# Eight chunks of the query projection moved into the row-tile pass, with V's two halves sharing one PSUM bank

**Trace summary.** How to read it: one execution, slowest core, us unless ns; L and a number is a source line. 1 busy time by engine, 2 the same in 40 slices (tenths; PEclk the granted TensorE clock), 3 DMA queues, 4 the chain that set the end, 5 groups by cost and what they waited for, 6 DMA issues and landing times.

```text
span 976.1 us, 20015 instructions; the slowest of 8 cores (962.9 to 976.1 us)
## 1 busy us (share of the span) xinstructions
PE 847.5 (87%) x6382; PEld 363.0 (37%) x6382; DVE 397.3 (41%) x759; ACT 661.1 (68%) x736; POOL 384.7 (39%) x434
## 2 busy tenths in 40 slices
PE   4579995969989987879999999999989999999774
PEld 2345462424444443433333333333323333333232
DVE  5753110055556554033433243333334545545235
ACT  4641011224544544668999999999999999999932
POOL 3332200045555654385465646644432112212200
PEclk9999997988999999989999999999999999999987
DMA  6597506302544551044123215542241222132102
GB/s 218 156 166 90 22 33 184 75 23 65 132 148 142 163 172 45 2 109 100 46 57 89 74 48 98 124 115 67 73 132 34 82 93 98 66 107 84 72 22 87
DMA packets 40904, 90.59 MB, mean 93 GB/s; under 512 B 14563, under 2 KB 15331, under 8 KB 39782
## 3 DMA queue, kind: packets, MB, share of 16 engines
q1 hardware_dynamic: 24662, 77.75, 26.7%
q0 software_dynamic: 16144, 11.57, 8.8%
HBM read 82.63 MB, written 17.70 MB: 103 GB/s over the span
## 4 chain that ended last, share of the span: by engine, by line
PE 66%; issue 8%; DMA 7%; ACT 6%; DVE 6%; POOL 3%; DVEq 3%; SPq 1%; ACTq 0%; POOLq 0%
PE pP L724 14%; PE pP L1140 12%; PE pA L1124 4%; PE pP L1124 4%; PE pB L1124 4%; PE pA L929 4%; ACT xt L1681 3%; DMA xt<-x 3%; PE pP L864 3%; DVEq L1278 2%; PE pB L945 2%; PE pP L717 2%; PE pA L913 1%; PE pB L913 1%; PE pB L803 1%
## 5 line engine op out<-in xcount | busy, mean ns | idle before, releaser
L1681 ACT ACTIVATE xt<-pA 128x1024 bf16<-128x1024 f32 x171 | 180.8, 1057 | 9.3 <-PE pA L1124 8.5
L1681 ACT ACTIVATE xt<-pB 128x1024 bf16<-128x1024 f32 x171 | 180.6, 1056 | 6.8 <-PE pB L1124 6.2
L1681 ACT ACTIVATE xt<-pP 128x1024 bf16<-128x1024 f32 x170 | 179.5, 1056 | 6.4 <-PE pP L1124 5.7
L1140 PE MATMUL pP<-xt,act 128*64 128x512 bf16 x1024 | 161.3, 394 | 1.2 <-ACT xt L1681 1.2
L724 PE MATMUL pP<-fmA,Wb 128*64 128x512 bf16 x768 | 100.2, 381 | 7.6 <-issue 7.5
L502 POOL TENSOR_TENSOR rr<-rr,mhalf 128x16 f32<-128x16 f32 (+1 forms) x24 | 93.7, 3903 | 24.0 <-DVE graw L1409 15.2
L536 POOL TENSOR_TENSOR handle<-act 128x512 bf16<-128x512 bf16 x48 | 54.3, 1132 | 109.6 <-DVE act L1431 109.6
L1431 DVE TENSOR_SCALAR act<-pP,qkb 128x512 bf16<-128x512 f32 x48 | 36.0, 751 | 105.1 <-PE pP L724 105.1
L1124 PE MATMUL pB<-act,act 64*128 64x512 bf16 x342 | 66.5, 384 | 8.6 <-ACT xt L1681 5.6
L1140 PEld LDWEIGHTS pP<-xt,act 128*64 128x64 bf16 x1024 | 36.7, 108 | 96.8 <-issue 96.8
L1124 PE MATMUL pA<-act,act 64*128 64x512 bf16 x342 | 66.7, 385 | 6.8 <-ACT xt L1681 5.0
(11 more groups left out here) (201 smaller groups left out, 1274.6 us busy)
## 6 DMA issues: line engine op xcount, KB each, us to landing
xt<-x SPq DMA_DIRECT2D x32, 512.0 KB, 5.8
xb<-xt SPq DMA_DIRECT2D x16, 512.0 KB, 6.9
xt<-rn SPq DMA_DIRECT2D x16, 512.0 KB, 6.0
xt<-rn SPq DMA_DIRECT2D x32, 256.0 KB, 3.9
scf<-rn SPq DMA_DIRECT2D x64, 128.0 KB, 3.1
xt<-xb SPq DMA_DIRECT2D x12, 512.0 KB, 3.7
y<-xt SPq DMA_DIRECT2D x12, 512.0 KB, 2.7
act<-bWk SPq DMA_DIRECT2D x8, 512.0 KB, 4.8
```

The source lines that it names most:

```text
L1140: mm = t.matmul(pS[64 * a:64 * a + 64, :], act1[:, 1024 * sc + 128 * hp + 64 * a: 1024 * sc + 128 * hp + 64 * (a + 1)], RB[:, 1024 * (i % ...
L1681: s.activation(RB[:, 1024 * (i % 4):1024 * (i % 4) + 1024], score_ps(i)[:], AF.Sigmoid, bias=-THRESH * SHARP, scale=SHARP).then_inc(at.sg, 1)
```

**Old kernel.**

| what | value |
|---|---|
| median of three runs | 979.03 us |
| the profiled execution's own time | 977.64 us |
| its span, slowest core (core 3) | 976.1 us |
| spans of the eight cores | 962.9 to 976.1 us |
| granted TensorE clock, die 0 / die 1 (share of full) | 0.967 / 0.970 |
| PE busy (TensorE matmul) | 847.5 us, 87% |
| ACT busy (ScalarE) | 661.1 us, 68% |
| DVE busy (VectorE) | 397.3 us, 41% |
| POOL busy (GpSimd) | 384.7 us, 39% |
| chain that ended last | PE 66%, issue 8%, DMA 7%, ACT 6%, DVE 6% |

**Reference program.**

```python
# attn_b, 16 heads of 64, T = 2048 tokens
q = l2norm(split_heads(x_norm @ Wq))
k = l2norm(split_heads(x_norm @ Wk))
v = split_heads(x @ Wv)
align = einsum('bhtd,bhsd->bhts', q, k)
resonance = sigmoid((align - THRESH) * SHARP)
modulation = resonance * (q @ gq)[..., :, None] * (k @ gk)[..., None, :]
collapse = einsum('bhts,bhsd->bhtd', modulation, v)
x = x + collapse_merged @ Wo + bo
```

**Change tried.** The eight chunks "A" of head pairs 4 to 7 (the first 1024 queries of the last eight heads) leave the attention. Each is computed in one of the iterations 9 to 16 of the row-tile pass (`row_chunk`): four of its eight matmuls after V's second half, four after the transposition `ffn_tw`, and ScalarE empties it at the end of its own iteration. As Q's weights are needed early, Wq is folded first (into Wb0) and Wk second (into Wb1). The chunk takes the second bank of `pB`, so V's two halves both use the first bank, and each waits until the half before it has been read. In the attention the sums of the moved jobs stay; the places are dealt anew, and sums from the ninth job on are given three places, not two. The last insertion lies one place earlier; position 141 stays the start of the last part.

```diff
@@ -224,6 +226,10 @@
     JPRE = 4
+    ROW0 = 9
+    ROWC = [CHUNKS.index((JOBS.index(("A", hp)), c)) for c in range(2)
+            for hp in range(4, HP)]
+    INS = [n for n in range(PRE, NCH) if n not in ROWC]
@@ -261,13 +267,18 @@
     slot = 3
-    for n_ in range(PRE, NCH):
+    for n_ in INS:
         j_, c_ = CHUNKS[n_]
...
         slot += 2
-        if c_ == 0 and j_ >= JPRE + 2:
-            SQ_AT[j_ - 1], GATE_AT[j_ - 1], TURN_AT[j_ - 2] = slot, slot + 1, slot + 1
-            slot += 2
+        if 10 <= j_ <= 2 * HP:
+            sums = j_ - 2 + c_ if c_ < 2 else 0
+        else:
+            sums = j_ - 1 if c_ == 0 and j_ > JPRE + 1 else 0
+        if sums:
+            SQ_AT[sums], GATE_AT[sums], TURN_AT[sums - 1] = slot, slot + 1, slot + 1
+            slot += 2 if sums < 8 else 3
     SQ_AT[NJ - 1], GATE_AT[NJ - 1], TURN_AT[NJ - 2] = slot + 1, slot + 2, slot + 2
@@ -321,7 +332,7 @@
     bv = Sems(nc, "bv", "mm ev")
-    pr = Sems(nc, "prep", "pj sq ce sp ss sg cl gr rt tr te wr rk rq nm vs")
+    pr = Sems(nc, "prep", "rj re pj sq ce sp ss sg cl gr rt tr te wr rk rq nm vs")
     at = Sems(nc, "att", "al sg av g0 g1 ev")
@@ -485,7 +496,7 @@
                 dc = it % DC
-                dst = Wb1 if it < DC else Wb0
+                dst = Wb0 if it < DC else Wb1
                 g.wait_ge((wf.ld0, wf.ld1)[it % 2], 16 * (it // 2 + 1))
@@ -531,7 +542,10 @@
         def square(n):
-            g.wait_ge(pr.ce, n - PRE + 1)
+            if n in ROWC:
+                g.wait_ge(pr.re, len(ROWC))
+            else:
+                g.wait_ge(pr.ce, INS.index(n) + 1)
             g.wait_ge(pr.ss, CHUNKS[n - 8][0] + 1)
@@ -547,11 +561,14 @@
         for p in range(P0):
-            for n in range(PRE, NCH):
+            for n in INS:
                 if CHUNK_AT[n] + 1 == p:
                     square(n)
+                    if n + 1 in ROWC:
+                        square(n + 1)
+                        square(n + 2)
                     if n + 1 == END[JOBS.index(("K", HP - 1))]:
-                        g.wait_ge(pr.pj, n + 1)
+                        g.wait_ge(pr.pj, PRE + INS.index(n) + 1)
                         wload(Wb1, "bWo", wl.bWo)
@@ -613,7 +630,7 @@
             y.dma_start(out=half(wst, i),
-                        in_=AP(dram["bWk" if i < DC else "bWq"], 128 * 1024 * (i % DC),
+                        in_=AP(dram["bWq" if i < DC else "bWk"], 128 * 1024 * (i % DC),
                                [[1024, 128], [1, 1024]])
@@ -688,7 +705,7 @@
             if p == CHUNK_AT[NCH - 1] + 2:
-                y.wait_ge(pr.pj, NCH)
+                y.wait_ge(pr.pj, PRE + len(INS))
                 y.dma_start(out=bo_all, in_=AP(dram["bbo"], 0, [[0, 128], [1, D]])
@@ -937,12 +954,11 @@
         def v_proj(k, nn):
-            if k >= 1:
-                t.wait_ge(bv.ev, 2 * (k - 1) + nn + 1)
+            t.wait_ge(bv.ev, 2 * k + nn)
             if nn == 0:
...
             for dc in range(DC):
-                mm = t.matmul(pB[:, 512 * nn:512 * (nn + 1)],
+                mm = t.matmul(pB[:, 0:512],
                               fmA[:, T * dc + 128 * k:T * dc + 128 * (k + 1)],
@@ -964,12 +980,12 @@
                 if n == 0:
-                    t.wait_ge(wf.fold, 8)
+                    t.wait_ge(wf.fold, 16)
                     t.wait_ge(ao.ev, TC)
...
                     t.wait_ge(lnC.ev, TC)
-                    t.wait_ge(wf.fold, 16)
+                    t.wait_ge(pr.re, len(ROWC))
                 elif n >= PRE:
@@ -982,6 +998,22 @@
                 mm.then_inc(pr.pj, 1)
+        def row_chunk(m, part):
+            hp, c = JOBS[CHUNKS[ROWC[m]][0]][1], CHUNKS[ROWC[m]][1]
+            if part[0] == 0:
+                t.wait_ge(wf.fold, 8)
+                t.wait_ge(lnC.ev, 4 * (c + 1))
+                if m >= 1:
+                    t.wait_ge(pr.re, m)
+            for dc in part:
+                mm = t.matmul(pB[:, 512:1024],
+                              Wb0[:, 1024 * dc + 128 * hp:1024 * dc + 128 * (hp + 1)],
+                              fmA[:, T * dc + 512 * c:T * dc + 512 * (c + 1)],
+                              start=(dc == 0), stop=(dc == DC - 1))
+            if part[-1] == DC - 1:
+                mm.then_inc(pr.rj, 1)
@@ -1046,8 +1078,12 @@
                 v_proj(it - 3, 1)
+            if ROW0 <= it <= TC:
+                row_chunk(it - ROW0, range(0, 4))
             if 1 <= it <= TC:
                 ffn_tw(ffB, it - 1, pW)
+                if ROW0 <= it:
+                    row_chunk(it - ROW0, range(4, 8))
                 bias_cols(it - 1)
@@ -1376,7 +1412,7 @@
                 i = it - 1
-                qv = qkb[:, DC * (i // DC):DC * (i // DC) + DC]
+                qv = qkb[:, DC:2 * DC] if i < DC else qkb[:, 0:DC]
                 v.wait_ge(wf.mm, i + 1)
@@ -1425,9 +1461,9 @@
         def kq_pair(p):
-            for n in range(PRE, NCH):
+            for n in INS:
                 if CHUNK_AT[n] + 1 == p:
-                    v.wait_ge(pr.pj, n + 1)
+                    v.wait_ge(pr.pj, PRE + INS.index(n) + 1)
                     v.tensor_scalar(chunk_dst(n), pF, chunk_bias(n), None, ALU.add
@@ -1636,7 +1672,7 @@
             s.activation(act1[:, 1024 * k + 512 * nn:1024 * k + 512 * (nn + 1)],
-                         pB[:, 512 * nn:512 * (nn + 1)], AF.Copy,
+                         pB[:, 0:512], AF.Copy,
                          scale=cfac[:, k:k + 1]).then_inc(bv.ev, 1)
@@ -1662,6 +1698,13 @@
                 v_evict(it - 3, 1)
+            if ROW0 <= it <= TC:
+                m = it - ROW0
+                hp = JOBS[CHUNKS[ROWC[m]][0]][1]
+                s.wait_ge(wf.acc, DC)
+                s.wait_ge(pr.rj, m + 1)
+                s.activation(chunk_dst(ROWC[m]), pB[:, 512:1024], AF.Identity,
+                             bias=qkb[:, DC + hp:DC + hp + 1]).then_inc(pr.re, 1)
```

**Effect.** Run time went up by 1.3%.

The changed kernel takes 990.29 us in the median, the kernel before 979.39 us beside it; the ratio is 1.0129 (95% interval 1.0071 to 1.0186), slower by 1.3%. The profiled execution took 997.84 us and is the longest of the changed kernel's; its spans go from 978.7 to 996.3 us, and core 7 is the slowest.

What follows compares the result with a forecast made beforehand. The prediction took TensorE's program order to bound the row-tile pass and ScalarE's sigmoids to pace the attention. It summed 979 + 20 - 7 = 992 us and predicted 991 us, 8 times in 10 between 979 and 1002.

Steps and rivals of the forecast that it cites:

- 20 us more in the pass: Row-tile pass: grows by about 20 us, from the added chunk matmuls and the delay at V's single bank.
- The wait for V's single bank: Row-tile pass: V's second half waits for ScalarE's read of the first; 0.8 us for some 14 iterations, 11 us.
- Why the wait is long: Row-tile pass: the read of V's first half stands behind the gate's sigmoid; TensorE would stand still for 1.1 us.
- The strongest way to the other side: Later waits absorb V's wait (+8 us in the pass), spaced sums free ScalarE's stalls (-13 us): 974 us; no separate chance.
- The moved matmuls: Row-tile pass: eight chunks of eight matmuls add about 1.2 us for each of eight iterations, 9 to 10 us.
- The half placed ahead of the bias columns: Row-tile pass: this half of the moved chunk fills TensorE's 0.55 us wait there; the rest has no gap.
- The attention's 7 us: Attention: eight chunks removed and fewer chunks following one another directly take 7 us off.
- eight chunks fewer: Attention: each removed chunk saves 0.7 us over ScalarE's free sigmoid pace, eight times 0.7 is 5.7 us.
- chunks following one another less closely: Attention: 15 freed positions become empty places behind the sums, so fewer chunks follow directly; 7 us with the 5.7.

**Why the prediction was right, and where its terms were not.**

The changed kernel is slower by 11 us in the medians, because TensorE stands still in each iteration of the row-tile pass until ScalarE has emptied the PSUM bank that V's two halves now share. With that one part of the change alone the kernel takes 994.4 us (1.0187 times the kernel before); with V's halves given a bank each and everything else kept it takes 977.7 us (0.9987). I had predicted 991 us, as 20 us more in the pass and 7 us less in the attention. The measured sum has other sizes: the pass grew by 25.0 us (230.8 to 255.8 in the median core of the profiled executions), and the attention gave back 6.9 us up to the start of its last part (position 141) and 3.8 us behind it.

- **The wait for V's single bank, forecast as 11 us, was mis-sized: it measures 16.4 us by itself (the pass grows from 230.8 to 247.2) and 17.8 us beside the moved chunks (238.0 to 255.8).** The step per iteration was nearly right, 0.8 forecast and 0.93 measured: 10.82 us become 11.75 in a quiet stretch, and the same 0.92 lies between 11.82 and 12.74 where a chunk is in the iteration. Taking 0.8 and not the 1.1 us read from the trace before had a sound reason: on core 3 before, VectorE stood 1.45 us for a load of x in that iteration, and in the changed kernel 1.17 us, so the gate's sigmoid came 0.28 us sooner. Fourteen such steps are 13.0 us. I had left out the end of the pass. The last three halves of V have no other work between them there, so matmul and read take turns. In the changed kernel (core 2, TensorE):

```profile
403.70 1.89 PE L961 MATMUL pB<-act,fmA 128*128 128x512 bf16 x8
406.62 1.89 PE L961 MATMUL pB<-act,fmA 128*128 128x512 bf16 x8 [1.03 <-ACT act L1674]
409.44 1.89 PE L961 MATMUL pB<-act,fmA 128*128 128x512 bf16 x8 [0.93 <-ACT act L1674]
412.47 3.61 PE L995 MATMUL pB<-fmA,Wb 128*128 128x512 bf16 x16 [1.14 <-ACT act L1674]
```

  From the start of these halves to the next chunk's it is 8.8 us (403.70 to 412.47). With own banks the same 24 matmuls run through, and it is 6.5 us (core 2 again):

```profile
390.66 5.34 PE L964 MATMUL pB<-act,fmA 128*128 128x512 bf16 x24
397.15 3.61 PE L998 MATMUL pB<-fmA,Wb 128*128 128x512 bf16 x16 [1.14 <-ACT act L1678]
```

  That is 2.3 us. One wait of TensorE for ScalarE's normalisation, also there, is 1.4 us longer with the shared bank (4.32 us, 2.90 with own banks, core 2 in both). Steps and end make 16.7 of the 17.8 us; for the remaining 1.1 us the runs show no single cause.

- **Why the wait is long was right: the read stands behind the gate's sigmoid in ScalarE's order, and that sigmoid waits for VectorE.** With the read put ahead of it and the bank still shared, an iteration takes 10.96 us and the kernel 979.7 us (ratio 1.0028); 10.5 of the 17.8 us return. The Trainium skill says in "PSUM — Partial Sum Buffer", section "Engine vs sequencer instructions", that ScalarE's queue is strictly first in, first out; the trace agrees: in one iteration of the changed kernel V's first half was done at 333.1 us, and its read started at 334.42, right behind the sigmoid of 334.25, which had waited 0.53 us for VectorE. The Trainium skill advises in "Perfetto Trace Analysis", section "Matmuls", to rotate independent groups of matmuls through PSUM banks so that a read overlaps the next group; not doing so costs 0.93 us an iteration here with the read behind the sigmoid, and 0.14 us with the read ahead of it.
- **The strongest way to the other side, that the iteration's later waits absorb the wait for the bank (8 us more in the pass, 974 us in all), did not come.** The pass grew by 25.0 us, and nothing of the delay is taken back within an iteration: V's second half starts 0.92 us later behind its transposition (1.37 us, 0.45 with own banks), and the iteration is longer by 0.93 us without a chunk and 0.92 with one.
- **The moved matmuls, forecast as 9 to 10 us, cost 7.2 us with own banks (230.8 to 238.0) and 8.6 us on top of the shared bank (247.2 to 255.8).** An iteration grows by 1.00 us for 1.73 us of matmuls; I had said 1.2. The half placed ahead of the bias columns fills the 0.55 us that TensorE waited there before, as forecast.
- **The attention's 7 us was right as a number, and one stop that nobody forecast hides how its parts divide.** I had put 5.7 us on there being eight chunks fewer and the other 1.3 us on chunks following one another less closely. The change leaves 15 empty places in the attention's timetable, one behind each late job's sums of squares and gates. With these taken out, and still eight chunks fewer, the stretch takes 287.6 us, not 283.0: 4.6 of the 6.9 us go with the empty places. They act mostly at one place, where a scaling on VectorE waits 6 us for a load and holds up the next sums and ScalarE's sigmoid: sigmoids that start late there by over 0.8 us cost 5.3 us without the empty places, 2.4 us with them and 1.5 us in the kernel before. Outside it the stretch takes 288.4 us before, 282.2 without the empty places and 280.9 with them. So the missing chunks bring 6.2 us there, close to the 5.7 us forecast, and the empty places 1.3 us. No kernel has the empty places with all the chunks, so the split is shown in this order only.
- **The 3.8 us behind the start of the last part were in nobody's sum.** Before, the scaling of the last chunks (L1424) reached VectorE ahead of an early addition of Wo's output (L1466) and waited there for its factors, and TensorE stood behind that addition, for 2.25 to 4.34 us on the eight cores. Before, VectorE and then TensorE, in the timelines of core 3:

```profile
728.48 0.69 DVE L1424 TENSOR_TENSOR act<-act,xt 128x512 bf16<-128x512 bf16 x1 [4.37 <-DMA xt<-rn]
729.09 0.68 DVE L1466 TENSOR_TENSOR xt<-pP,xt 128x512 f32<-128x512 f32 x1
```

```profile
726.60 0.62 PE L1140 MATMUL pP<-xt,act 128*64 128x512 bf16 x4
730.03 0.39 PE L1124 MATMUL pB<-act,act 64*128 64x512 bf16 x2 [2.81 <-DVE xt L1466]
```

  In the new timetable, where the last scaling stands one place earlier, TensorE stands for no such addition on any core of the changed kernel, and the stretch takes 213.0 us in the median core, with V in one bank or two. VectorE on core 0, after:

```profile
736.71 1.29 DVE L1460 TENSOR_TENSOR act<-act,xt 128x512 bf16<-128x512 bf16 x2 [0.22 <-DMA xt<-rn]
738.61 0.69 DVE L1502 TENSOR_TENSOR xt<-pP,xt 128x512 f32<-128x512 f32 x1 [0.61 <-PE pP L741]
```

  With the old timetable and one bank it takes 215.5 us, and TensorE's wait is there (2.25 to 3.29 us). With the empty places taken out the last scaling comes 16 places earlier than before, ahead of this stretch, and it takes 213.0 us too. That the places of the last jobs do it is read from these traces; no kernel moved them alone.

So 991 us met 990.3 us partly by luck: two errors lie on opposite sides, 5 us too little in the pass and nearly 4 us too little gain in the attention, in its last part. These sizes are of the profiled executions, whose stages differ by 15.8 us in all; in the timed medians it is 11 us, and no trace shows which stage is shorter in the other executions.

**What to carry to other kernels.**

Before two results share a PSUM bank to free one for something else, look up where the reader of the first stands in its engine's program order, and what that engine waits for just ahead of it: that instant, not the length of the read, is when the second result can start. If the bank must be shared, let the new guest share it, not the stream that alternates: here the moved chunk cost 1.00 us an iteration in V's first bank and 0.99 us in a bank of its own, while V in one bank cost 0.93 us on top. And when work leaves a stretch, test by itself what the freed places do there; here taking the empty places behind the sums away cost 4.6 us, 1.3 us of it along the whole stretch and most of the rest where they had been the slack for one late load.

**What the runs showed that I had not expected.**

The granted TensorE clock fell further at the end of the pass. In the 30 us that begin 10 us after the start of the last output matmul it is 0.94 on all eight cores before, and 0.82 to 0.94 after. With own banks for V eight of its matmuls also took 3.53 us there, behind a stop of 2.90 us (core 2), so the clock falls without the shared bank too. Core 0 before has 0.95 of the full clock from 371 to 395 us, and after 0.81 from 385 to 412 us (stretch, us, busy us by engine, PEclk, DMA share, GB/s); first before, then after:

```profile
371.00:395.00 24.00, 20.11 (x111) 9.04 (x112) 3.11 (x6) 11.50 (x17) 3.14 (x8) 0.95 0.06 23
```

```profile
385.00:412.00 27.00, 19.67 (x97) 8.70 (x96) 5.75 (x14) 8.62 (x11) 7.44 (x14) 0.81 0.10 39
```

In that stretch after, TensorE had stood for 4.32 us behind ScalarE's normalisation, and eight matmuls of V then took 3.62 us where they take 1.89 at the full clock (2.4 GHz): they ran at the lower level of 1.2 GHz.

```profile
391.15 1.01 PE L734 MATMUL pP<-ident,scf 128*128 128x128 bf16 x8 [4.32 <-ACT scf L1613]
391.96 3.62 PE L961 MATMUL pB<-act,fmA 128*128 128x512 bf16 x8
```

The slowest cores, which set the time, lost more than the median. Cores 6 and 7 of the changed kernel's profiled execution took 262.1 and 268.1 us for the pass, the six others 251.4 to 258.9. On both, a load of x came late in one early iteration (VectorE waited 2.41 us on core 7 where 1.17 is usual), the wait for V's bank grew to 2.79 us, and the matmuls behind it ran in part at the lower clock (granted 0.65 of the full one from 272 to 280 us on core 7): 5.19 us for the 16 of the output, where 3.62 is usual. That iteration and the next took 15.2 and 13.8 us, not 11.75. On core 7:

```profile
264.79 1.23 DVE L1407 TENSOR_TENSOR xt<-pA,xt 128x1024 f32<-128x1024 f32 x1 [2.41 <-DMA xt<-x]
269.85 2.72 PE L961 MATMUL pB<-act,fmA 128*128 128x512 bf16 x8 [2.79 <-ACT act L1674]
274.40 5.19 PE L946 MATMUL pA<-act,fmA 128*128 128x512 bf16 x16
```

The third finding is how additive the pass is. Bank and chunk each lengthen an iteration by about 0.9 and 1.0 us, alone or together (10.82, 11.75, 11.82 and 12.74 us), although in all four VectorE and GpSimd are busy for no more than 30 of the 50 us from 300 to 350 us, and the DMA engines for half (one core of each).
